# A store's wait moved past a stage's end, and two items ahead of the bias products in the next attention's lead

## The chip, the cores and the metric

The kernel runs on the 8 NeuronCores of one Trainium2 chip, cores 0 to 3 on one die and 4 to 7 on the other. Every core runs the same program on its own share of the tokens, and no core talks to another. The metric is the device time of the slowest core in microseconds, lower is better; the median of several executions is given. Engines are named as the profile names them: PE is TensorE's matrix products (PEld its weight loads), DVE is VectorE, ACT is ScalarE, POOL is GpSimd, SP is SyncE, which here only issues transfers.

## What is computed

A residual network with four blocks, each followed by a layer norm without weights:

```python
x = layernorm(x + attention0(x))      # 16 heads of 16, rotary q and k, full softmax over 2048 tokens
x = layernorm(x + tree_ffn(x))        # 255 sigmoid gates -> 256 leaf probabilities -> leaf values
x = layernorm(x + attention1(x))      # 16 heads of 16, causal, with relative keys and relative values
x = layernorm(x + small_ffn(x))       # 64 features, each through its own 16 hidden units

# attention1, the part that matters here
att = einsum('bhtd,bhsd->bhts', q, k) * scale + einsum('bhtd,tsd->bhts', q, rk)   # rk = embk[t - s]
att = softmax(where(causal, att, -inf))
y   = einsum('bhts,bhsd->bhtd', att, v) + einsum('bhts,tsd->bhtd', att, rv)
```

x has 2 batches of 2048 tokens with 256 channels. Four cores share a batch. Each core makes all keys and values of its batch; in the second attention it answers only for 4 of the 16 token tiles.

## The kernel before

Five stages follow one another, each a block of its own with one program for each engine: `a_` (qkv_stage: projections, rotation, q and k split into three bf16 parts and stored to the DRAM tensor QKS), `b_` (full_attention_stage), `m_` (middle_stage: norm, tree, second projections), `f_` (relative_attention_stage) and `g_` (the end). At the end of a block all engines meet: each drains, tells the others, and goes on only when all have come. In the profile these instructions have line 88 at the end of `a_` and line 1422 at the end of `m_`. Within a block the order on each engine is written out by hand, and semaphores are the only tie between engines.

**The seam from `a_` to `b_`.** The first stage has eight work items, K0 Q0 K1 K2 K3 Q1 Q2 Q3 (four blocks of 512 tokens for keys and for queries). For each, ScalarE writes three parts into one of three PARTS buffers; SP's `store(j)` (L118) sends it to QKS with two transfers, and `load(j)` (L126) waits for that store and loads the stack of the first head quad back, into KS_first or into QS_first0 to 2, six transfers for a query block. SP ends with `store(Q3)` and, at L156, a wait until it has landed. VectorE meanwhile takes maxima of the first scores (L413) and ends with an addition (L447) of a folded bias. PARTS and other buffers of `a_` are given back at the end of the block, and `b_` puts its own buffers (QS3, MT, MX1 and others) there.

**The start of `b_`.** A unit is one query block of one head quad; 16 units. Its row maxima must be known before its exponentials. So `b_` begins with a lead: 16 items on TensorE (max_products, L496) and VectorE (L824), eight for unit 0 and eight for unit 1. After the ninth item VectorE closes unit 0 (NEG, L833), Pool splits it (L641 to L645), TensorE turns it (L680), ScalarE copies it (L787) and SP and ScalarE send it as two rows into the query stack (`store_rows`, L592; L801). Then the scores (L697), exponentials (L808) and values (L707) run. SP's queue in `b_` is: wait for Pool's three fills (L631 to L633), `store_rows(0)`, then for each unit u `load_queries(u + 3)`, at u = 0 also the keys of quad 1 and all weights, and `store_rows(u + 1)`. Query block 2 of quad 0 is not among them, since `a_` has loaded it.

**The lead of `f_`.** The second attention works in four head quads u with four query tiles t each. Its lead, for quad 0, is a list of items: for each t an `l` item (four 128-column products, VectorE L1345), four `b` items (a band of 256 + 128 columns, one for each head, VectorE L1350 adds the relative bias and takes the maximum), for t = 3 four `s` items (L1343), at last `m` (the maxima turned and split). After each tile's `b` items VectorE makes NEG (L1356), Pool MR (L1169 to L1173), and ScalarE `probs(0, t)`, four exponentials of the band (L1296). Items cycle through three PSUM banks, so TensorE is at most three items ahead of VectorE. Beside them stands `rows_ahead(t)`: the products of queries and relative keys for quad 1, four products of 256 columns (bias_products, L965) into a bank of pST, copied by ScalarE (L1303) to RB; SP stores RB to DRAM (`keep_bias`, L980) and later loads it as a band (`fetch_bias`, L986). TensorE in the kernel before makes rows_ahead(0) and (1) first, then the items; rows_ahead(2) and (3) come behind the last `b` item of tiles 1 and 2. ScalarE's order is rows 0, rows 1, probs 0, probs 1, rows 2, probs 2, rows 3, probs 3. Behind the lead the steps run: scores (L1181, L1239), exponentials and copies (L1320, L1323), values (L1250), with the items of the next quad between them. The first step that needs the maxima of quad 0 waits for two rows that Pool sends (`store_rows`, L1156).

Of the kernel before, what the change touches and what calls it, by code (L numbers as in the profile page):

```python
# [61 lines left out]
def qkv_stage(nc, sem, pre, ident, VR, BCV, src, QKS, first):  # L62
# [13 lines left out]
    x_loaded, t_loaded = ([sem(pre + f"{name}_loaded{i}") for i in range(UNITS)] for name in ("x", "t"))  # L76
    stored = [sem(pre + f"stored{i}") for i in range(3)]
    early_ready, early_taken = sem(pre + "early_ready"), sem(pre + "early_taken")
    k_loaded = lambda c: sem(f"b_k_chunk{c}" if c < UNITS - 1 else "b_k_loaded0")
    early = [(t, p, chunk) for chunk in range(EARLY_CHUNKS) for t in range(QUAD) for p in range(2)]  # L80

    K0, Q0, K1, K2, K3, Q1, Q2, Q3 = range(8)
# [5 lines left out]
    with ExitStack() as c:  # L88
# [15 lines left out]
        def _(sp):  # L104
# [13 lines left out]
            def store(j):  # L118
                part, blk = WORK[j]
                sp.wait_ge(lo_ready, j + 1)  # L120
                for e in range(2):
                    dst = QKS[side(j), :, e * P:(e + 1) * P, cols(blk)]
                    sp.dma_start(dst.rearrange("s f t -> f s t"), PARTS[j % 3][:, :, e, :]).then_inc(stored[j % 3], 16)

# [26 lines left out]
            sp.dma_start(BC[:, :], src["bc"].partition_broadcast(P)).then_inc(fold_loaded, 16)  # L151
            for j in (K1, K2, K3, Q1, Q2):
                store(j)
                load(j)
            store(Q3)
            sp.wait_ge(stored[Q3 % 3], 32 * (Q3 // 3 + 1))  # L156

# [327 lines left out]
def load_query_stack(eng, QS, QKS, quad, I, loaded):  # L485

    for high in range(2):
        for row, src in stack_parts(QKS[0], SPLIT_Q, half_heads(quad, high), slice(I * BLK, (I + 1) * BLK)):
            eng.dma_start(QS[stack_rows(row, high), 2 * high:2 * high + 2, :], src).then_inc(loaded, 16)
# [19 lines left out]
def full_attention_stage(nc, sem, pre, ident, AO, QKS, VR, first, finished, X, BIAS, fetch, fetched, mask, wt, WG, WL):  # L509
# [16 lines left out]
    q_loaded = [sem(pre + f"q_loaded{i}") for i in range(4)]  # L526
    k_loaded = [sem(pre + f"k_loaded{i}") for i in range(2)]
    S_TILES, ST_BANKS, PTS = 2, 3, 4
    units = [(quad, I) for quad in range(NQUAD) for I in range(UNITS)]
# [23 lines left out]
    with ExitStack() as c:  # L553
# [23 lines left out]
        def _(sp):  # L577

            def load_queries(u):
                quad, I = units[u]  # L580
                if u >= 4:
                    sp.wait_ge(st_ready, after_unit(u - 4))
                load_query_stack(sp, QS[u % 4], QKS, quad, I, q_loaded[u % 4])

# [7 lines left out]
            def store_rows(u):  # L592
                sp.wait_ge(st_taken, place["m", u] + 1)
                for high in range(2 if u else 1):
                    for part in range(2):
                        row = part if high else SROWS + part
                        sp.dma_start(QS[u % 4][row:row + 1, 2 * high:2 * high + 2, :], MT[16 * part + 8 * high:16 * part + 8 * high + 8, :]).then_inc(m_loaded, 16)

            sp.wait_ge(set_up, 3)
            store_rows(0)  # L600
            for u in range(NU):
                if u + 3 < NU:
                    load_queries(u + 3)
# [10 lines left out]
        def _(pool):  # L614

            def relative_rows():
# [9 lines left out]
                for i in range(3):  # L626
                    pool.wait_ge(st_ready, after_unit(NU - 4 + i))
                    pool.memset(first["QS"][i][MASK_ROW:MASK_ROW + 1, :, :], 1.0).then_inc(row_ones, 1)
                    pool.wait_ge(row_ones, i + 2)

            pool.memset(QS[3][0:32, 2:4, :], 0.0).then_inc(set_up, 1)  # L631
            pool.memset(KS[1][0:32, 2:4, :], 1.0).then_inc(set_up, 1)
# [140 lines left out]
        def _(act):  # L773
# [16 lines left out]
            def take_out(u):  # L790
# [4 lines left out]
                nc.scalar.activation(OC[u % 2][:, :], pST[n % ST_BANKS][:, :], ACT.Copy).then_inc(st_taken, 1)  # L795

            take_max(0)
            act.wait_ge(set_up, 3)
# [18 lines left out]
        def _(dve):  # L817
# [90 lines left out]

            for item in lead:
                do_item(item)  # L910
            for s in range(NS):
# [77 lines left out]
def relative_attention_stage(nc, sem, pre, ident, AO, QQ, KK, VR, RS, PS, first, finished, fetch, fetched):  # L989
# [58 lines left out]
    with ExitStack() as c:  # L1048
# [130 lines left out]
        def _(pe):  # L1179
# [81 lines left out]
            pe.wait_ge(q_loaded[1], 16 * STACK_LOADS)  # L1261
            rows_ahead(0)
            rows_ahead(1)
            for item in lead:
                do_item(item)
                if item[0] == "b" and item[2:] in ((1, 3), (2, 3)):
                    rows_ahead(item[2] + 1)
# [903 lines left out]
```

## Time and profile before

| | us |
|---|---|
| median of 3 runs | 1144.31 |
| lowest, highest of them | 1142.03, 1249.72 |
| the profiled execution | 1142.47 |
| its longest span (core 0) | 1140.7 |
| spans of the other cores | 1133.0 to 1139.2 |

The profile shows one execution with all eight cores; its page is that of the slowest, core 0. A span runs from a core's first to its last instruction, the profiled time has 1.8 us around it. Times in the rows are us from the start of the core's own span. "PEclk" is TensorE's granted clock as a share of 2.4 GHz. A line of the timeline gives start, duration, engine, line, operation, target and sources, shapes and count of what was merged into it, and in brackets how long the engine had been idle and what ended that.

### The profile page before, as it was taken

To read this page: it belongs to the slowest core of one execution; us is meant where nothing else is said; L and a number is where in the kernel's file an instruction comes from. 1 tells how busy PE (TensorE), PEld (TensorE's weight loads), DVE (VectorE), ACT (ScalarE), POOL (GpSimd) and SP (SyncE) were. 2 spreads that over 40 slices of the span, in tenths; PEclk is the share of its full clock that TensorE was granted. 3 is DMA by queue.
4 is the path that set the end of the run, shared out by engine and by line. 5 is a ranking of instruction groups with operands and counts; after the bars stand their busy time and mean duration, and the time that the engine had idled before them with its cause. 6 is when DMAs were issued, how large, how long until landed. Compare 5 with 4: busy or idle time off the path is not lost. (4 is left out here: it accounts for less than half of the span.)

```text
span 1140.7 us, 17768 instructions; the slowest of 8 cores (1133.0 to 1140.7 us)
## 1 busy us (share of the span) xinstructions
PE 1042.1 (91%) x6396; PEld 395.3 (35%) x6474; DVE 894.3 (78%) x1319; ACT 810.1 (71%) x1555; POOL 152.8 (13%) x356
## 2 busy tenths in 40 slices
PE   6877999999999999999999999998898879999882
PEld 3431222222222222222222222233677535565451
DVE  4798888888888988988889888843688878777215
ACT  3423888888888888888888888886355258778764
POOL 4011400000000000000000000160387410000001
PEclk9996999999999999999999999999899859999986
DMA  7645200003000003000000000000205899998400
GB/s 205 160 145 138 87 14 15 2 15 70 1 15 16 1 15 71 1 15 15 1 15 15 1 1 1 1 2 13 64 1 153 241 260 254 286 268 250 111 28 19
DMA packets 75318, 85.12 MB, mean 75 GB/s; under 512 B 8439, under 2 KB 71383, under 8 KB 74456
## 3 DMA queue, kind: packets, MB, share of 16 engines
q1 hardware_dynamic: 74654, 83.42, 26.7%
q8 instruction: 52, 0.85, 0.3%
q10 hardware_dynamic: 320, 0.53, 0.2%
q14 instruction: 36, 0.29, 0.1%
q0 software_dynamic: 256, 0.03, 0.0%
HBM read 51.92 MB, written 31.72 MB: 73 GB/s over the span
## 5 line engine op out<-in xcount | busy, mean ns | idle before, releaser
L808 ACT ACTIVATE b_PT<-b_pST 128x512 f32<-128x512 f32 x1024 | 555.5, 598 | 124.6 <-PE b_pST L697 96.7
L824 DVE TENSOR_REDUCE b_MX<-b_pS 128x2 f32<-128x1024 f32 x256 | 302.2, 1221 | 38.4 <-PE b_pS L496 38.4
L824 DVE TENSOR_REDUCE MX_first<-b_pS 128x2 f32<-128x1024 f32 x232 | 273.7, 1221 | 33.3 <-PE b_pS L496 33.3
L707 PE MATMUL b_pO<-b_PT,VR 128*32 128x512 f32 x2048 | 273.5, 606 | 6.6 <-ACT b_PT L808 0.4
L697 PE MATMUL b_pST<-QS_first,KS_first 98*128 98x512 bf16 (+1 forms) x712 | 218.1, 387 | 0.3 <-ACT b_PT L808 0.3
L697 PEld LDWEIGHTS b_pST<-QS_first,KS_first 98*128 98x128 bf16 (+1 forms) x768 | 59.2, 97 | 236.3 <-ACT b_PT L808 170.4
L496 PE MATMUL b_pS<-KS_first,QS_first 64*128 64x512 bf16 x720 | 116.4, 393 | 15.0 <-ACT b_PT L808 5.4
L641 POOL CAST b_NHI<-b_NEG 128x16 bf16<-128x16 f32 x16 | 3.2, 198 | 595.1 <-DVE b_NEG L833 593.2
L707 PEld LDWEIGHTS b_pO<-b_PT,VR 128*32 128x32 f32 x2048 | 40.7, 108 | 107.5 <-issue 106.3
L1320 ACT ACTIVATE f_PT<-f_pST 128x256 f32<-128x256 f32 (+1 forms) x112 | 52.4, 477 | 30.7 <-PE f_pST L1239 30.5
L697 PE MATMUL b_pST<-b_QS,KS_first 98*128 98x512 bf16 (+1 forms) x237 | 72.6, 384 | 0.2
L1323 ACT ACTIVATE f_PT<-f_pST 128x768 f32<-128x768 f32 (+3 forms) x104 | 63.8, 634 | 4.6 <-PE f_pST L1181 4.5
L1343 DVE TENSOR_REDUCE FMX<-f_pS 128x1 f32<-128x512 f32 x76 | 50.1, 688 | 10.4 <-PE f_pS L975 9.5
L496 PEld LDWEIGHTS b_pS<-KS_first,QS_first 64*128 64x128 bf16 x720 | 32.0, 93 | 73.6 <-issue 34.9
L1250 PE MATMUL f_pO<-f_PT,VR 128*32 128x128 f32 (+3 forms) x512 | 48.0, 447 | 0.2 <-ACT f_OT L1288 0.2
L697 PEld LDWEIGHTS b_pST<-b_QS,KS_first 98*128 98x128 bf16 (+1 forms) x256 | 20.9, 97 | 78.1 <-ACT b_PT L808 58.8
L332 ACT ACTIVATE a_PARTS<-a_pair 128x1024 bf16<-128x1024 f32 x24 | 23.8, 1024 | 30.6 <-DVE a_pair L407 19.1
L496 PE MATMUL b_pS<-KS_first,b_QS 64*128 64x512 bf16 x256 | 40.0, 384 | 2.4 <-ACT b_PT L808 2.0
L413 DVE TENSOR_REDUCE MX_first<-a_pair 128x2 f32<-128x1024 f32 x24 | 28.2, 1219 | 3.9 <-PE a_pair L496 3.9
L1366 DVE RECIPROCAL f_REC<-f_pS 128x16 f32<-128x16 f32 x4 | 1.0, 258 | 37.3 <-PE f_pS L1214 37.2
L1181 PE MATMUL f_pST<-QS_first,KS_first 99*128 99x384 bf16 (+3 forms) x104 | 25.0, 282 | 1.9 <-ACT f_PT L1323 1.1
L1525 POOL TENSOR_SCALAR m_TMP<-m_DEV,m_VAR 128x1 f32<-128x1 f32 x72 | 26.3, 371 | 2.5
(252 smaller groups left out, 1223.3 us busy)
## 6 DMA issues: line engine op xcount, KB each, us to landing
f_REL<-PS SPq DMA_DIRECT2D x16, 512.0 KB, 8.8
QKS<-a_PARTS SPq DMA_DIRECT2D x16, 384.0 KB, 3.5
BD_first<-RS SPq DMA_DIRECT2D x8, 768.0 KB, 6.7
RS<-f_RB SPq DMA_DIRECT2D x12, 512.0 KB, 10.1
f_BD<-RS SPq DMA_DIRECT2D x8, 768.0 KB, 8.3
PS<-BD_first SPq DMA_DIRECT2D x16, 320.0 KB, 10.7
PS<-f_BD SPq DMA_DIRECT2D x16, 320.0 KB, 7.7
QS_first<-QKS SPq DMA_DIRECT2D x72, 64.0 KB, 2.0
```

The lines of the kernel that those rows point to most:

```text
L413: nc.vector.tensor_reduce(max_part(first["MX"][0], *early[i]), item_bank(i)[:, :, :], AX_X, ALU.max).then_inc(early_taken, 1)
L496: ins = nc.tensor.matmul(bank[:, e, :], QS[rows, h, t * P:(t + 1) * P], KS[rows, h, chunk * BLK:(chunk + 1) * BLK], start=True, stop=True, ...
L697: nc.tensor.matmul(bank[:, :], KS[u // UNITS % 2][rows, h, j * P:(j + 1) * P], QS[u % 4][rows, h, :], start=True, stop=True).then_inc(st_r ...
L707: ins = nc.tensor.matmul(pO[DP * h:DP * (h + 1), :], value_weights(VR, j, u // UNITS * QUAD + h), PT[s % PTS][:, h, :], start=(j == 0), st ...
L808: nc.scalar.activation(PT[s % PTS][:, h, :], pST[n % ST_BANKS][:, :], ACT.Exp).then_inc(st_taken, 1)
L824: nc.vector.tensor_reduce(max_part(MX[u % 2], t, p, chunk), pS[n % S_TILES][:, :, :], AX_X, ALU.max).then_inc(item_taken, 1)
L1181: return nc.tensor.matmul(out, stationary, moving, start=True, stop=True)
L1250: ins = nc.tensor.matmul(pO[DP * h:DP * (h + 1), lo * P:BLK], w, PT[s % PTS][:, h, lo * P:BLK], start=(s == first_step[u]), stop=(s == las ...
L1320: nc.scalar.activation(PT[s % PTS][:, 2 * hh:2 * hh + 2, cols], pST[hh][:, :, cols], ACT.Copy).then_inc(exp_done, 1)
L1323: nc.scalar.activation(PT[s % PTS][:, 2 * hh:2 * hh + 2, cols], pST[hh][:, :, cols], ACT.Exp).then_inc(exp_done, 1)
L1343: nc.vector.tensor_reduce(MX[t][:, h, 2 - cc:3 - cc], bank[:, :], AX_X, ALU.max).then_inc(item_taken, 1)
L1525: nc.gpsimd.tensor_scalar(TMP[:, i:i + 1], column(DEV, i), column(DEV, i), column(VAR, i), ALU.mult, ALU.mult).then_inc(rooted[s], 1)
```

## The change

In `a_`, the stores of Q2 and Q3 count on two new semaphores `last_stored`; SP no longer loads query block 2 there and no longer waits for Q3's store. In `b_`, SP loads query blocks 2 and 3 first of all, each behind its `last_stored`; Pool waits for both ahead of its fills, ScalarE ahead of its first copy, VectorE ahead of the ninth item. In `f_`, TensorE makes the first two lead items ahead of rows_ahead(0) and the next three ahead of rows_ahead(1).

```diff
 (qkv_stage, SP)
+    last_stored = [sem(f"b_last_stored{i}") for i in range(2)]
             def store(j):
...
+                done = stored[j % 3] if j < Q2 else last_stored[j - Q2]
...
-                    sp.dma_start(dst..., PARTS[j % 3][:, :, e, :]).then_inc(stored[j % 3], 16)
+                    sp.dma_start(dst..., PARTS[j % 3][:, :, e, :]).then_inc(done, 16)
...
-            for j in (K1, K2, K3, Q1, Q2):
+            for j in (K1, K2, K3, Q1):
                 store(j)
                 load(j)
+            store(Q2)
             store(Q3)
-            sp.wait_ge(stored[Q3 % 3], 32 * (Q3 // 3 + 1))
 (full_attention_stage, SP)
             def load_queries(u):
...
+                if u < 4:
+                    sp.wait_ge(last_stored[u - 2], 32)
                 load_query_stack(sp, QS[u % 4], QKS, quad, I, q_loaded[u % 4])
...
+            load_queries(2)
+            load_queries(3)
             sp.wait_ge(set_up, 3)
             store_rows(0)
             for u in range(NU):
-                if u + 3 < NU:
+                if 0 < u < NU - 3:
                     load_queries(u + 3)
 (POOL)
+            for done in last_stored:
+                pool.wait_ge(done, 32)
             pool.memset(QS[3][0:32, 2:4, :], 0.0).then_inc(set_up, 1)
 (ACT)
+            for done in last_stored:
+                act.wait_ge(done, 32)
             take_max(0)
 (DVE)
             for item in lead:
+                if item[1] == 1 and number[item] == last_of(0) + 1:
+                    for done in last_stored:
+                        dve.wait_ge(done, 32)
                 do_item(item)
 (relative_attention_stage, PE)
             pe.wait_ge(q_loaded[1], 16 * STACK_LOADS)
-            rows_ahead(0)
-            rows_ahead(1)
-            for item in lead:
+            for i, item in enumerate(lead):
                 do_item(item)
+                if i in (1, 4):
+                    rows_ahead(i // 4)
                 if item[0] == "b" and item[2:] in ((1, 3), (2, 3)):
                     rows_ahead(item[2] + 1)
```

## Rows read from the trace of the kernel before

**Rows 1.** The page: busy shares by engine, and TensorE's granted clock in 40 slices
```profile
PE 1042.1 (91%) x6396; PEld 395.3 (35%) x6474; DVE 894.3 (78%) x1319; ACT 810.1 (71%) x1555; POOL 152.8 (13%) x356
...
PEclk9996999999999999999999999999899859999986
```

**Rows 2.** The view of the cores: span and mean granted clock
```profile
core 0: 1140.7 us, clock 0.958
core 1: 1139.2 us, clock 0.959
```

**Rows 3.** Line 88 on core 0: durations ns, first and last start us
```profile
L88 SPq DRAIN  x1: 7/7/7, 81.0 to 81.0; - x1
L88 DVEq DRAIN  x1: 458/458/458, 81.7 to 81.7; - x1
...
L88 DVEq EVENT_SEMAPHORE  x1: 21/21/21, 82.3 to 82.3; - x1
```

**Rows 4.** Line 88 on core 1
```profile
L88 SPq DRAIN  x1: 7/7/7, 83.5 to 83.5; - x1
```

**Rows 5.** Timeline of core 0, start of the second attention
```profile
916.80 1.86 PE L965 MATMUL f_pST<-ES,QS_first 96*128 96x256 bf16 x8 [2.05 <-PEq L1422]
...
918.46 3.82 PE L1181 MATMUL f_pS<-KS_first,QS_first 97*128 97x128 bf16 x20
...
919.13 0.69 DVE L1345 TENSOR_REDUCE FMX<-f_pS 128x4 f32<-128x512 f32 x1 [2.65 <-PE f_pS L1181]
...
919.74 0.55 DVE L1350 CUSTOM_DVE_ANT_0 BD_first<-f_pS,BD_first 128x384 f32<-128x384 f32 x1
919.80 1.28 ACT L1296 ACT_TABLE_LOAD   x1
...
920.21 0.55 DVE L1350 CUSTOM_DVE_ANT_0 BD_first<-f_pS,BD_first 128x384 f32<-128x384 f32 x1
...
921.84 0.68 DVE L1345 TENSOR_REDUCE FMX<-f_pS 128x4 f32<-128x512 f32 x1
```

**Rows 6.** Timeline of core 0, end of that lead
```profile
934.02 2.13 ACT L1296 ACTIVATE BD_first<-BD_first,f_MR 128x384 f32<-128x384 f32 x4 [2.11 <-POOL f_MR L1173]
...
936.29 0.66 PE L1239 MATMUL f_pST<-ident,BD_first 128*128 128x128 f32 x2 [1.79 <-ACT BD_first L1296]
...
944.02 0.59 PE L1181 MATMUL f_pST<-QS_first,KS_first 99*128 99x512 bf16 x2 [0.67 <-DMA QS_first<-f_MT]
```

**Rows 7.** Timeline of core 0, lead of the first attention
```profile
86.81 3.51 POOL L633 MEMSET KS_first<- 2x4096 bf16 x1
...
92.04 1.22 DVE L824 TENSOR_REDUCE b_MX<-b_pS 128x2 f32<-128x1024 f32 x1
...
95.12 1.54 SPq L597 DMA_DIRECT2D QS_first<-b_MT  x2
...
96.71 3.15 SPq L489 DMA_DIRECT2D b_QS<-QKS  x6
...
100.53 1.03 PE L697 MATMUL b_pST<-QS_first,KS_first 98*128 98x512 bf16 x2
```

**Rows 8.** The first band of quad 1: issue, use, and us to landing
```profile
926.57 0.78 SPq L986 DMA_DIRECT2D f_BD<-RS  x1
...
938.17 0.56 DVE L1350 CUSTOM_DVE_ANT_0 f_BD<-f_pS,f_BD 128x384 f32<-128x384 f32 x1
...
f_BD<-RS SPq DMA_DIRECT2D x1, 768.0 KB, 7.7
```

**Rows 9.** Stretches of core 0: busy PE, PEld, DVE, ACT, POOL; clock, DMA share, GB/s
```profile
934.00:940.00 6.00, 4.08 (x25) 3.08 (x29) 2.88 (x10) 3.62 (x8) 1.21 (x2) 0.50 1.08 313
940.00:946.00 6.00, 5.33 (x49) 2.88 (x49) 4.59 (x10) 4.04 (x9) 0.59 (x3) 0.80 1.10 266
```

**Rows 10.** Landing of the two row transfers of L1156, cores 0 and 3
```profile
DMA to landing us min/median/max: 6.4/6.9/7.4
...
DMA to landing us min/median/max: 5.4/5.7/5.9
```

More of the change, by code:

```diff
@@ L120, in store @@
                 sp.wait_ge(lo_ready, j + 1)
+                done = stored[j % 3] if j < Q2 else last_stored[j - Q2]
                 for e in range(2):
                     dst = QKS[side(j), :, e * P:(e + 1) * P, cols(blk)]
-                    sp.dma_start(dst.rearrange("s f t -> f s t"), PARTS[j % 3][:, :, e, :]).then_inc(stored[j % 3], 16)
+                    sp.dma_start(dst.rearrange("s f t -> f s t"), PARTS[j % 3][:, :, e, :]).then_inc(done, 16)
             def load(j):
@@ L527, in full_attention_stage @@
     k_loaded = [sem(pre + f"k_loaded{i}") for i in range(2)]
+    last_stored = [sem(pre + f"last_stored{i}") for i in range(2)]
     S_TILES, ST_BANKS, PTS = 2, 3, 4
```

## The prediction

> **What bounds the kernel now.** The page comes first. TensorE is busy for 91% of the span [rows 1], so most of the time is set by the products of the first attention and of the second. No edit here removes or adds a product, so only the places where TensorE is not the bound can give anything. The page's clock line [rows 1] has low digits at such places: slice 4 of 40 (the seam between the first stage and the first attention) and slices 32 and 33 (the seam between the middle stage and the second attention). These are the two places that the diff touches.
>
> The view of the cores comes second. Core 0 ends last at 1140.7 us, core 1 at 1139.2 [rows 2], the others before them. The time is that of the slowest core, so an edit is worth what it gives core 0, or core 1 once core 0 has won more than 1.5 us.
>
> The third view is the end of the first stage, where all engines meet (the instructions of line 88). On core 0 SP's drain, which stands behind its wait for the last store, is at 81.0; VectorE's drain begins at 81.7 and lasts 0.46, and VectorE is let go at 82.3 [rows 3]. So on core 0 the seam waits for VectorE's last work, the last maxima and then the addition of L447, and the store had landed about 1.1 us before. On core 1 SP's drain comes only at 83.5 [rows 4], and if VectorE is done there at about the same time as on core 0, the store is the last thing on that core. The seam by itself is cheap: from the end of VectorE's drain at 82.16 to 82.3 on core 0.
>
> The fourth view is the timeline of the second attention's lead on core 0 [rows 5]. TensorE's first eight products (L965, rows_ahead(0) and rows_ahead(1)) start at 916.80, the first lead item at 918.46, and VectorE's first reduction at 919.13, after 2.65 us of idleness. From there VectorE goes from item to item at the pace of its own instructions (919.13, 919.74, 920.21). At the lead's end ScalarE's last four exponentials start at 934.02 and take 2.13 us, after 2.11 us of waiting for Pool's MR, which follows VectorE's NEG; TensorE's first step at 936.29 waits for the exponentials [rows 6]. So the lead's length is set by VectorE, and VectorE starts late because TensorE does something else first.
>
> **First edit: the wait on the last stores.** The wait moves from the seam to the next stage, to SP, Pool, ScalarE and VectorE. On core 0 SP is no longer late, but it was not late before: gain 0. On core 1 the gain is 83.5 - 82.3 = 1.2 us (bounds 0 and 1.2).
>
> Each wait's new place needs its cover. Pool stands before its three fills, which end at 86.81 + 3.51 = 90.32, while the first thing that needs them is SP's row store at 95.12 [rows 7]: 4.8 us of cover, and the stores have landed by 81.0 on core 0 and 83.5 on core 1. VectorE stands before the ninth item, which starts at 92.04 [rows 7], ScalarE before the copy that feeds the rows of 95.12: both 8 us or more behind the landing. What is left is the cost of a satisfied wait on VectorE, which bounds this lead: a semaphore instruction there takes 0.021 us [rows 3], two of them 0.04, and the bounds are 0 (it passes while the engine is still busy) and 0.1. I take 0.
>
> **The moved loads.** The six transfers of query block 2 leave the first stage, and those of block 3 leave the place behind store_rows(0); all twelve are now issued at the seam. One block takes SP 3.15 us to issue [rows 7], so twelve take some 6.3 us, from 82.3 to 88.6. That is before SP's wait for Pool's fills ends (90.3) and before the rows at 95.12, so nothing queued behind them on SP (rows, keys of quad 1, the weights) becomes later. Keys and weights are issued about 3.2 us earlier, at 96.7 instead of 99.9. Nobody waits for them there: TensorE's first score at 100.53 follows the lead's last item with no wait named [rows 7], and block 2 is wanted only two units later. Gain 0. Without the cover of Pool's fills, rows issued by more than the present distance of 5.4 us to the scores too late would move the scores one for one; SP would have to be held to 95.12 for the first of it.
>
> At this seam the Trainium skill (DMA: Bandwidth & Descriptors, Latency and other measured facts) puts the fixed cost of a transfer at about 2 us, mostly the receipt. By it the dropped wait would give up to 2 us, and the sum would be 1139.5 us; core 0's rows show the receipt done before VectorE is, and that time would be one of case (b) below.
>
> **Second edit: items before the bias products.** On core 0 the eight products of L965 take 918.46 - 916.80 = 1.66 us, 0.21 each for 256 columns; so a 128-column product is taken as 0.105 and a band item (256 and 128 columns) as 0.32. The l item's first product comes 0.67 before VectorE starts on it (918.46, 919.13), its last one thus 0.67 - 3 x 0.105 = 0.35 before [rows 5]. The granted clock is 5 tenths in the whole of slice 33, 912.6 to 941.1 [rows 1], that is 1.2 GHz, so these prices hold for the new order too.
>
> Now the new order. The l item starts at 916.80, VectorE at 917.47, which is 1.66 earlier. VectorE's spacing is 0.61 from l to the first band item, 0.47 from band to band, and 0.68 from the last band item through NEG to the next l (921.84 - 919.74 less three times 0.47) [rows 5]. Band item 0 is issued at 917.22 and is ready in time; VectorE takes it at 918.08 and is free at 918.55. But rows_ahead(0) stands in between on TensorE, four products, 0.85 us: band item 1 starts at 918.39, its second product at 918.60, so VectorE can have it at 918.95. It stalls 0.40 us. Items 2 and 3 go at 919.42 and 919.89. TensorE is done with item 3 at about 919.35, then rows_ahead(1) takes it to 920.20, and the second l item is ready at 920.20 + 0.67 = 920.87, while VectorE is free at 919.89 + 0.68 = 920.57: another 0.30. So the second l item starts at 920.87 instead of 921.84. Of 1.66 us, 0.70 is given back, and **0.97 us** is left. From there the order of the lead is the old one.
>
> ScalarE has room for it. Its two copies of rows end where the table load starts, at 919.80 [rows 5]; each takes about 1 us. Behind the later products they end at some 919.7 and 921.5, and the table load (1.28) at 922.8. That can hold back the first probs only. The last one takes the full 0.97, as ScalarE idles 2.11 us ahead of it [rows 6].
>
> SP issues the two RS stores 0.8 and 1.7 us later than now, as the copies end so much later. The first band load of quad 1 that follows them is issued at 926.57 and landed 7.7 us later, at 934.3; VectorE wants it at 938.17 [rows 8], then at 937.2. The slack of 2.9 us covers the 1.7. The same holds for the keys of quad 1, wanted by the same items.
>
> **The sum** on core 0: 0 (seam) + 0 (loads, waits) - 0.97 (lead) = -0.97. The profiled execution took 1142.47 us with a span of 1140.7, so 1142.47 - 0.97 = **1141.5 us**. The median of the runs shown is 1144.31 and the lowest 1142.03, so the profiled one lies near the low end.
>
> **Rivals.** (a) The mask rows hold the gain. At 944.02 TensorE waits 0.67 us for the transfer QS_first<-f_MT [rows 6]. The DMA share in 934 to 940 is 1.08 [rows 9]: all sixteen engines are full of SP's transfers. Pool's two row transfers take 6.4 and 7.4 us to land in it [rows 10]. If the rows come out when that backlog lets them and not so long after their issue, the 0.97 us turns into a longer wait at this place, and the time is 1142.5. For it: the same two took 5.4 and 5.9 us on core 3 [rows 10], so something other than their 4 KB sets their landing; against it: that backlog itself follows ScalarE's exponentials, which come 0.7 to 1 us earlier. The Trainium skill (same page, Issuing engines are not separate DMA queues) says that transfers of all issuing engines interleave on the same sixteen; by that rule it would be this case. The trace agrees as far as the latency goes.
>
> (b) The seam counts after all. Cores 0 and 1 are only 1.5 us apart at the end. If in another execution the slowest core is one that the store holds, it wins up to 1.2 us more: 1142.47 - 0.97 - 1.2 = 1140.3. With no stall behind the rows_ahead products, the lead would give 1.66 and the time 1139.6.
>
> (c) Slower: the clock comes back late. The mean clock of 940 to 946 is 0.80 [rows 9], so 0.4 of these 6 us, until about 942.4, are at the lower level, 6.1 us after the first step's start. The forecast lets this point move with the first step. If it stays at 942.4, the 0.97 us won are spent at half speed and give only 0.5. If the clock returns d later than 942.4, TensorE loses d / 2, so it decides from d = 1.0, a return at 943.4. If it returns only at 946, the loss is 1.8 - 0.5 = 1.3: 1143.8 us. For it: nothing in the program ties the return to the first step, and the stretch at the lower level is long already; against: nothing in the new order makes TensorE idler. The Trainium skill (TensorE: Matmul & The Clock Gate, What's actually happening) has activity release the throttle; by that rule earlier dense work means an earlier return, and the forecast stands.
>
> **How the numbers follow.** Forecast 0.45, (a) 0.2, (b) 0.15, (c) 0.2. Upward I add the distance of the shown median to the profiled time, 1.8: 1143.8 + 1.8 = 1145.6; downward the lowest run was 0.4 below it: 1139.6 - 0.4 = 1139.2. The range is 1139.0 to 1145.6. 2% of this kernel is 23 us, about what a measurement can tell from no change; no case comes near it: within 0.98, faster 0.01, slower 0.01.
>
> **What would show it.** Seam: SP's drain ahead of VectorE's on all eight cores. Lead: VectorE's first item 0.67 us after TensorE's first product and not 2.3; idle stretches of 0.4 and 0.3 us before band item 1 and the second l item; the first step 18.5 us behind TensorE's first product instead of 19.5. For (a): the wait at QS_first<-f_MT grown from 0.7 to 1.6. For (c): the mean clock of the six us behind the first step. Wrong would be a lead that is not shorter, or a wait of VectorE for f_BD.

## The result, and the profile after

| | before, us | after, us |
|---|---|---|
| median of 6 runs each, same chip | 1143.17 | 1137.89 |
| lowest, highest | 1140.25, 1284.81 | 1136.44, 1241.37 |
| the profiled execution | 1142.47 | 1136.88 |
| its spans, mean of the eight cores | 1135.8 | 1131.9 |

The ratio is 0.9965, with an interval of 0.9951 to 0.9978: 4.0 us faster (2.5 to 5.6). By the 2% bound this is no change, as forecast. In us it is four times the forecast, and the median lies 1.1 us below the range's low end. The highest time of the changed kernel is an execution in which the cores of one die ran at a lower granted clock (0.86 against 0.96); the ratio leaves such executions of both kernels out.

The page of the changed kernel, which answers to [rows 1], and the view of its cores, which answers to [rows 2]:

```profile
span 1135.1 us, 17850 instructions; the slowest of 8 cores (1129.7 to 1135.1 us)
PE 1053.2 (93%) x6474; PEld 395.4 (35%) x6474; DVE 893.5 (79%) x1319; ACT 810.0 (71%) x1555; POOL 152.6 (13%) x356
...
PEclk9997999999999999999999999999899869999986
...
core 0: 1129.9 us, clock 0.965
core 1: 1132.6 us, clock 0.966
core 3: 1134.8 us, clock 0.958
core 6: 1135.1 us, clock 0.961
```

VectorE, ScalarE and Pool are busy for the same time as before. (TensorE's record of before lacks 78 of 6474 products, so its 1042 against 1053 us shows no difference of work.) The gain is in idle time. Cores 0 and 1, the slowest before, are so no longer; core 6 ends last.

To find the time I cut each core's timeline at marks that both kernels have. Mean of eight cores, with the lowest and highest, in us:

| stretch | before | after |
|---|---|---|
| start to the end of the last addition of L447 (first stage) | 78.3 (75.6-82.2) | 76.5 (75.4-77.6) |
| from there to Pool's first fill of the first attention (the seam) | 0.7 (0.3-1.5) | 0.4 (0.3-0.4) |
| first exponential of unit 0 to that of unit 1 | 43.9 (43.3-45.4) | 43.3 (42.5-43.8) |
| second attention: first product to first step (the lead) | 19.5 (all) | 18.4 (18.2-18.5) |
| first step to the first step that needs the rows of maxima | 7.4 (6.3-8.2) | 7.3 (5.9-8.2) |

The prediction calls the last of these the mask rows; here that step is the masked step. The first line of the table, 1.8 us, I don't put down to the change: over the ten profiled executions of this pair and of the first two groups of experiments below it lies anywhere from 76.5 to 78.8, both ends are kernels with the changed first stage, and the means of the four with the old first stage (77.6) and the six with the new (77.7) are alike. So 1.8 of the 3.9 us between the two profiled executions are luck of this pair. The other lines are tested below.

The seam on core 1, line 89, which answers to [rows 4]; then the same line on core 6:

```profile
L89 SPq DRAIN  x1: 102/102/102, 72.5 to 72.5; - x1
L89 DVEq DRAIN  x1: 464/464/464, 77.0 to 77.0; - x1
```

```profile
L89 SPq DRAIN  x1: 137/137/137, 71.9 to 71.9; - x1
L89 DVEq DRAIN  x1: 461/461/461, 76.4 to 76.4; - x1
```

SP is out of the first stage 4.5 us before VectorE on both.

The lead on core 3, as the timeline has it (answers to [rows 5], and below the dots to [rows 6]):

```profile
911.34 0.91 PE L1195 MATMUL f_pS<-KS_first,QS_first 97*128 97x128 bf16 x6 [2.05 <-PEq L1436]
911.96 0.69 DVE L1359 TENSOR_REDUCE FMX<-f_pS 128x4 f32<-128x512 f32 x1 [0.94 <-PE f_pS L1195]
912.03 1.06 PE L979 MATMUL f_pST<-ES,QS_first 96*128 96x256 bf16 x4
...
912.57 0.55 DVE L1364 CUSTOM_DVE_ANT_0 BD_first<-f_pS,BD_first 128x384 f32<-128x384 f32 x1
...
913.45 0.56 DVE L1364 CUSTOM_DVE_ANT_0 BD_first<-f_pS,BD_first 128x384 f32<-128x384 f32 x1 [0.33 <-PE f_pS L1195]
...
915.37 0.69 DVE L1359 TENSOR_REDUCE FMX<-f_pS 128x4 f32<-128x512 f32 x1 [0.20 <-PE f_pS L1195]
915.99 1.28 ACT L1310 ACT_TABLE_LOAD   x1
...
927.55 2.13 ACT L1310 ACTIVATE BD_first<-BD_first,f_MR 128x384 f32<-128x384 f32 x4 [2.29 <-POOL f_MR L1187]
929.83 0.66 PE L1253 MATMUL f_pST<-ident,BD_first 128*128 128x128 f32 x2 [1.79 <-ACT BD_first L1310]
937.99 0.59 PE L1195 MATMUL f_pST<-QS_first,KS_first 99*128 99x512 bf16 x2 [2.38 <-DMA QS_first<-f_MT]
```

VectorE starts 0.62 us behind TensorE's first product instead of 2.33. It is then held ahead of the second band item, which comes 0.88 us behind the first instead of 0.47, and ahead of the second l item, which comes 1.92 us behind the second band item instead of 1.63 [rows 5]. That is 0.41 + 0.29 = 0.70 us given back of 1.71. (The idle times in brackets, 0.33 and 0.20, are smaller: they leave out part of the longer spacing.) The first step comes 929.83 - 911.34 = 18.49 us behind the first product, against 19.49.

Behind the first step two things changed that cancel. The windows have the same distance to the first step as those of [rows 9] (the first begins 2.29 us ahead of it; same columns):

```profile
927.54:933.54 6.00, 4.08 (x29) 3.11 (x29) 3.01 (x10) 3.63 (x8) 1.21 (x2) 0.54 1.09 306
933.54:939.54 6.00, 3.62 (x46) 2.02 (x38) 3.68 (x9) 3.68 (x8) 0.58 (x3) 1.00 1.08 320
```

The granted clock of the second window is 1.00, on seven of the eight cores; before it was 0.78 to 0.90 on all eight. Full level thus begins 3.2 us after the first step on core 3 (8% of the first window are at it). In the kernel before it began 6.1 us after it on core 0 and 4.9 to 5.7 us after it on the other seven. But TensorE, further along by then, ran into the mask rows: core 3 waits 2.38 us for QS_first<-f_MT, and the mean of that wait over the cores went from 0.8 to 1.4 us. So the masked step stands where it stood, 7.3 to 7.4 us behind the first step on the mean.

### The profile page after: what moved, and what is told of

Same layout as the page of the kernel before. It is cut to its first block and busy times, and to the rows that moved or that the text cites. A ratio compares the mean times of both kernels' runs of the same rounds, so it can differ in the third digit from the quotient of the medians.

```text
span 1135.1 us, 17850 instructions; the slowest of 8 cores (1129.7 to 1135.1 us)
## 1 busy us (share of the span) xinstructions
PE 1053.2 (93%) x6474; PEld 395.4 (35%) x6474; DVE 893.5 (79%) x1319; ACT 810.0 (71%) x1555; POOL 152.6 (13%) x356
## 5 line engine op out<-in xcount | busy, mean ns | idle before, releaser
L706 PE MATMUL b_pST<-QS_first,KS_first 98*128 98x512 bf16 (+1 forms) x768 | 234.3, 387 | 0.0
L706 PE MATMUL b_pST<-b_QS,KS_first 98*128 98x512 bf16 (+1 forms) x256 | 78.5, 384 | 0.3
```

The costliest lines, as they stand in the source:

```text
L706: nc.tensor.matmul(bank[:, :], KS[u // UNITS % 2][rows, h, j * P:(j + 1) * P], QS[u % 4][rows, h, :], start=True, stop=True).then_inc(st_r ...
```

## The experiments

Each kernel was timed beside the kernel before on the same chip, in three groups of four kernels. "Core mean" is the mean of the eight spans, averaged over the executions that the ratio uses; its standard error is 0.15 to 0.6 us in the first two groups, and I use it where parts of a microsecond matter. All kernels of the third group, the kernel before too, ran some 12 us longer than in the first two. On the cores that made it so the granted clock was lower in the first stage and at the start of the first attention (core 0 of row0_first: 0.81 from 40 to 60 us and 0.72 from 95 to 140, where core 0 of the changed kernel has 1.00 and 0.97). These kernels are compared with each other only, and their core means, with errors of 1 to 2 us, are left out.

| kernel | median, us | before, us | ratio (interval) | core mean against before |
|---|---|---|---|---|
| lead_alone | 1142.86 | 1145.14 | 0.9992 (0.9959-1.0025) | 1136.3 / 1137.4 |
| store_alone | 1142.13 | 1145.14 | 0.9981 (0.9963-1.0000) | 1135.7 / 1137.4 |
| wait_back | 1140.48 | 1145.14 | 0.9971 (0.9956-0.9987) | 1134.8 / 1137.4 |
| adds_later | 1146.61 | 1145.14 | 1.0001 (0.9966-1.0037) | 1137.7 / 1137.4 |
| after_again | 1142.41 | 1144.84 | 0.9966 (0.9943-0.9989) | 1134.7 / 1137.8 |
| fetch_late | 1141.38 | 1144.84 | 0.9984 (0.9953-1.0015) | 1136.2 / 1137.8 |
| q3_early | 1145.42 | 1144.84 | 0.9998 (0.9976-1.0019) | 1136.9 / 1137.8 |
| rows_later | 1146.42 | 1144.84 | 1.0015 (0.9999-1.0031) | 1139.2 / 1137.8 |
| after_third | 1155.01 | 1156.88 | 0.9978 (0.9963-0.9993) | |
| row0_first | 1156.72 | 1156.88 | 0.9992 (0.9982-1.0002) | |
| act_turns | 1159.47 | 1156.88 | 1.0012 (0.9997-1.0028) | |
| table_first | 1155.91 | 1156.88 | 0.9984 (0.9973-0.9996) | |

### The halves

**lead_alone**: the kernel before with the new order in the lead alone.

```diff
 pe.wait_ge(q_loaded[1], 16 * STACK_LOADS)
-rows_ahead(0)
-rows_ahead(1)
-for item in lead:
+for i, item in enumerate(lead):
     do_item(item)
+    if i in (1, 4):
+        rows_ahead(i // 4)
```

> Only the second edit: two lead items of the second attention ahead of rows_ahead(0), three more ahead of rows_ahead(1); the first stage and the first attention as before. Theory A (the lead is worth what its item chain says, 1.0 us on a core whose clock is at the lower level, 1.3 where it is at the higher): first step 18.2 to 18.5 us behind TensorE's first product instead of 19.5, and the time 1.0 to 1.3 us below the kernel before. Rival B (the mask rows or the clock give it back later): lead shorter by 1 us, time unchanged within 0.3 us. Rival C (the lead accounts for nearly all of the 4 us): time 3 to 5 us lower.

**store_alone**: the changed kernel with the old order in the lead (the same lines the other way round).

> Only the first edit: the last stores' wait and the loads of query blocks 2 and 3 moved; the lead of the second attention as before. Theory A (two things were hidden behind it: the seam's wait for the store, up to 1.3 us on a core, and Pool's 16 bias additions, which wait for the weights' fetch and hold the maxima of unit 1, up to 2.5 us on a core): the time 2 to 3.5 us below before, the seam 0.3 to 0.4 us on all cores, TensorE's wait at the turned maxima of unit 1 gone on all cores. Rival B (as the prediction had it, 0 to 1.2 us): at most 1.2 us. Rival C: the 4 us are the lead's, 0 here.

The lead alone shortens the lead to 18.2-18.5 us on all cores and takes 1.1 us off the core mean. The first stage's edit alone leaves the lead at 19.5 and takes 1.7 us off, where 2 to 3.5 were expected before it ran and the prediction had none on core 0. 1.1 + 1.7 = 2.8, with standard errors of 0.7 and 0.4, and the two together gave 2.6 (wait_back, which as the next test shows keeps nearly all of both) and 3.1 (after_again): the halves add, within those errors. In the ratio of the slowest cores lead_alone can't be told from no change. So the prediction's lead is right by its timeline, and by the core means more than half of the gain comes from the part it had at nothing.

The clock goes with the lead: in lead_alone five cores have 1.00 in the second of the two windows above and three 0.78; in store_alone all eight have 0.78 to 0.89.

### The seam: the wait, or what stands in SP's queue

**wait_back**: the changed kernel with the wait put back at the end of the first stage, the loads staying moved.

```diff
 store(Q2)
 store(Q3)
+sp.wait_ge(last_stored[Q3 - Q2], 32)
```

> The changed kernel with the wait for the store of Q3 put back at the end of the first stage; the loads of query block 2 stay in the next stage. Theory A (what made the store late was SP's queue: six loads of block 2 behind the landing of Q2's store; with them gone the store of Q3 is issued at once and lands before VectorE is done): same time as the changed kernel within 0.3 us, seam 0.3 to 0.5 us. Rival B (the wait itself costs): seam 0.8 to 1.5 us on half of the cores, time 0.5 to 1.2 us above the changed kernel.

With the wait in its old place the seam is 0.3 to 0.5 us on all cores, and the time is as good as the changed kernel's. Line 89 of core 1, then the nearest case, core 6:

```profile
L89 SPq DRAIN  x1: 32/32/32, 75.0 to 75.0; - x1
L89 DVEq DRAIN  x1: 464/464/464, 76.4 to 76.4; - x1
```

```profile
L89 DVEq DRAIN  x1: 464/464/464, 79.3 to 79.3; - x1
L89 SPq DRAIN  x1: 61/61/61, 79.9 to 79.9; - x1
```

In the kernel before the store was last on four of the eight cores. Core 1 is one: VectorE's drain there begins at 81.8 and takes 0.46, and SP's follows only at 83.5 [rows 4].

```profile
L88 DVEq DRAIN  x1: 458/458/458, 81.8 to 81.8; - x1
```

What made the wait cost something is seen in SP's timeline on core 1, first of the kernel before, then of the changed one:

```profile
76.00 2.92 SPq L489 DMA_DIRECT2D QS_first<-QKS  x6
78.97 1.17 SPq L123 DMA_DIRECT2D QKS<-a_PARTS  x2
```

```profile
71.61 0.89 SPq L125 DMA_DIRECT2D QKS<-a_PARTS  x2
77.74 3.78 SPq L491 DMA_DIRECT2D QS_first<-QKS  x6
```

Before, load(Q2) stood between the last two stores. Its six loads of query block 2 first waited on SP for Q2's store to land, then took 2.92 us to issue, and only then was Q3's store issued, at 78.97, to land by 83.5 [rows 4]. Without the loads in front the same store goes at 71.61, which is 5.8 us ahead of the end of the last addition of L447 (77.4) instead of 3.2 (82.2). The store was late through what stood in front of it in SP's queue; the wait passed that on to the seam. Moving the loads is thus enough. No kernel moved the wait and left the loads, so whether moving the wait alone would have been enough too is not shown.

### The hidden chain behind the first seam

Unit 0 of the first attention is 0.5 us shorter on the mean (43.87 to 43.34), and 45.4 us, the longest, is gone. Core 4 of before shows why. The view of waits (total idle, times, longest), and the timeline:

```profile
PE b_pST L680 <- POOL b_MR L645: 4.1, 2, 2.5
...
108.57 0.91 SPq L608 DMA_DIRECT2D X<-L_attn_x  x1
...
136.22 0.20 POOL L641 CAST b_NHI<-b_NEG 128x16 bf16<-128x16 f32 x1
137.12 0.27 PE L680 MATMUL b_pST<-ident,b_MR 128*32 128x128 f32 x1 [2.54 <-POOL b_MR L645]
```

Pool adds the bias to X in unit 0, sixteen additions in 11.00 us, as soon as the fetch of X has landed; here they run from 125.15 to 136.15. The next thing in Pool's queue is MR of unit 1, and TensorE turns that before it goes on. SP issues that fetch last of twelve, behind the loads of block 3. The fetch is late, Pool is late, TensorE stands 2.5 us. Of the 4.1 us, 1.5 is the wait of the lead, which all cores have. The same on core 4 of the changed kernel:

```profile
PE b_pST L689 <- POOL b_MR L654: 1.5, 1, 1.5
...
100.85 0.97 SPq L615 DMA_DIRECT2D X<-L_attn_x  x1
116.14 11.03 POOL L659 TENSOR_TENSOR X<-X,BCV 128x256 f32<-128x256 f32 x16 [28.13 <-DMA X<-L_attn_x]
131.34 0.20 POOL L650 CAST b_NHI<-b_NEG 128x16 bf16<-128x16 f32 x1 [4.17 <-issue]
132.25 0.27 PE L689 MATMUL b_pST<-ident,b_MR 128*32 128x128 f32 x1
```

Pool is idle for 4.17 us ahead of its MR: there is slack now. In the kernel before four of eight cores had more than the 1.5 us (2.0, 2.9, 4.1, 3.0), core 0, whose rows the prediction reads, had not. In the changed one none has.

**adds_later**: the kernel before, with the additions behind MR of unit 1 instead of MR of unit 0.

```diff
-if u == 0:
-    pool.wait_ge(max_ready, 1)
+if u == 1:
+    pool.wait_ge(max_ready, 2)
     pool.wait_ge(fetched, 16 * len(fetch))
```

> The kernel before, with Pool's 16 bias additions placed behind the maxima of unit 1 instead of ahead of them; nothing else. Theory A (these additions, late because the fetch of X lands late, hold TensorE at the turn of unit 1's maxima): from the first exponential to the first of unit 1 43.0 us at most on all cores instead of 43.3 to 45.4, time 1 to 2.5 us below before. Rival B (the extra time of unit 0 comes from something else, such as the clock): 43.3 to 45.4 as before, same time.

**fetch_late**: the changed kernel with the loads of block 3 put back behind the row stores, which puts the fetch back as well.

```diff
 load_queries(2)
-load_queries(3)
 sp.wait_ge(set_up, 3)
 store_rows(0)
+load_queries(3)
```

> The changed kernel with one line moved: SP loads query block 3 behind store_rows(0) again, so keys and the weights' fetch are issued 3 us later than in the changed kernel, as before. Theory A (the earlier fetch is what frees Pool): from the first exponential to the first of unit 1 43.3 to 46 us again on several cores, with TensorE waiting for Pool's MR at the turn of unit 1's maxima; seam still 0.4 us; the time 1 to 2.5 us above the changed kernel. Rival B (the removed wait at the seam or the moved block 2 did it): same as the changed kernel within 0.3 us.

**q3_early**: the kernel before with only the loads of block 3 taken forward, ahead of the wait for the fills.

```diff
+load_queries(3)
 sp.wait_ge(set_up, 3)
 store_rows(0)
 for u in range(NU):
-    if u + 3 < NU:
+    if 0 < u < NU - 3:
         load_queries(u + 3)
```

> The kernel before with one line moved: SP loads query block 3 before it waits for Pool's fills, so keys and fetch are issued 3 us earlier; first stage with its wait and lead of the second attention as before. Theory A: from the first exponential to the first of unit 1 42.5 to 43.8 us on all cores without a wait for Pool's MR, seam still up to 1.5 us on some cores, first step 19.5 us behind the lead's first product; time 1 to 2.5 us below before. Rival B: same as before.

**after_again**: the changed kernel once more, beside these.

> The changed kernel itself once more, beside the others of this call. Theory A (seam 0.4 us, Pool's late additions up to 3.7 us on a core, lead 1.0 to 1.3): 2.5 to 3 us below before as a mean over the cores, some 4 us for the slowest core, which is the one that Pool held longest; same as the kernel with the wait put back (1140.5 us median). Rival B (the first comparison was a lucky one): 1 to 1.5 us below before.

Unit 0 in us, mean of eight cores and longest: after_again 43.3 and 44.2, q3_early 43.3 and 43.8, adds_later 43.2 and 43.6, against fetch_late 44.6 and 48.5, and lead_alone, whose fetch is late too, 44.4 and 47.4. fetch_late on core 3, waits and timeline:

```profile
PE b_pST L689 <- POOL b_MR L654: 5.8, 2, 4.3
...
126.80 11.00 POOL L659 TENSOR_TENSOR X<-X,BCV 128x256 f32<-128x256 f32 x16 [35.39 <-DMA X<-L_attn_x]
137.86 0.20 POOL L650 CAST b_NHI<-b_NEG 128x16 bf16<-128x16 f32 x1
138.76 0.27 PE L689 MATMUL b_pST<-ident,b_MR 128*32 128x128 f32 x1 [4.26 <-POOL b_MR L654]
```

So the chain is shown from both sides: moving the fetch back brings the wait back, and moving either the fetch or the additions takes it away. Its size in the total is less sure. fetch_late is 1.5 us above after_again in the core mean (1136.2, 1134.7; standard error 0.5), and its unit 0 is 1.3 us longer; but the ratios of the slowest cores overlap (0.9984 and 0.9966). q3_early is 0.9 us below the kernel before in the core mean (error 0.6) and not below it in the time of the slowest core, where 1 to 2.5 us were expected: its seam struck two cores, as told below. adds_later is a miss in the total. Its unit 0 is short on every core, but its core mean, 1137.7 with an error of 0.6, is not below the kernel before; its seam is as before (0.3 to 1.3), and its middle stage is 127.0 us long against 125.4 before, but so is store_alone's (126.9), which was faster. Why the total didn't follow stays open.

q3_early also turned up how bad the old seam can be. On cores 6 and 7 it was 6.5 and 6.2 us. Core 6, line 88 and SP's timeline:

```profile
L88 DVEq DRAIN  x1: 456/456/456, 77.9 to 77.9; - x1
L88 SPq DRAIN  x1: 7/7/7, 84.6 to 84.6; - x1
```

```profile
75.38 2.92 SPq L489 DMA_DIRECT2D QS_first<-QKS  x6
78.34 1.75 SPq L123 DMA_DIRECT2D QKS<-a_PARTS  x2
```

The first stage there is the old one. The last store is issued once VectorE has nearly ended, and takes 4.5 us from the end of its issue to the drain. Those two cores were this execution's slowest by 4.5 us, 1143.0 and 1143.5 against at most 1138.5. That is what the prediction's bound of 1.2 us for the seam missed. Of the 32 cores profiled with the old first stage (before, lead_alone, adds_later, q3_early) these two had a seam of more than 6 us and no other one above 1.6; such a stall is rare and long, and it picks the core that sets the time.

Taken over the profiled executions of the first two groups and the pair, the parts add up better than in the pair alone. The seam was 1.0 us on the mean of those 32 cores and 0.4 with the new first stage. Unit 0 was 44.3 us where the fetch is late and the additions are early (before, lead_alone, fetch_late) and 43.2 in the seven others. With 1.1 for the lead that is 0.6 + 1.1 + 1.1 = 2.8 us, against 2.6 and 3.1 in the core means. It is an average over few executions, and the seam's part leans on q3_early.

### The order within the lead

**rows_later**: the changed kernel with TensorE's rows_ahead spread behind lead items 5, 9, 12 and 15, and ScalarE's copies and probs in turns.

```diff
-                if i in (1, 4):
-                    rows_ahead(i // 4)
-                if item[0] == "b" and item[2:] in ((1, 3), (2, 3)):
-                    rows_ahead(item[2] + 1)
+                if i in (5, 9, 12, 15):
+                    rows_ahead((5, 9, 12, 15).index(i))
...
+            for t in range(4):
+                rows_ahead(t)
+                probs(0, t)
```

> The changed kernel with rows_ahead(0) to (3) behind lead items 5, 9, 12 and 15 instead of 1, 4, 9 and 14, and ScalarE taking turns rows t, probs t. TensorE is then up to three items ahead of VectorE when a rows_ahead comes. Theory A (the 0.70 us that VectorE idles ahead of band item 1 and the second l item is given back only because TensorE has no lead there): first step 0.4 to 0.6 us earlier than in the changed kernel, 17.7 to 18.0 us behind the first product, and the time lower by as much, less than a comparison can tell. Rival B (the later stores of quad 1's bias rows hold VectorE at the first band of quad 1): the same lead, but VectorE idle for f_BD, time as the changed kernel or above.

**act_turns**: the changed kernel with ScalarE's half of that edit alone.

> The changed kernel, TensorE as it is, but ScalarE's order in the lead rows t, probs t in turn, so that the second copy of bias rows comes behind the first four exponentials. Theory A (what made the kernel with later rows slower is the later store of the bias rows of quad 1 in SP's queue, with keys, bands and probabilities behind it on full transfer engines): second RS store 3 us later, the stretch from the first masked step to the end stage 1 to 4 us longer than the 163 us of the changed kernel, the time above the changed kernel by as much, VectorE waiting for the store of RB in the steps. Rival B (that kernel was slow through TensorE's later products): stretch 163 us, same time.

rows_later should have won back the two stalls and have a lead of 17.7 to 18.0 us; it has 18.5, as before the edit. The two stalls are gone (on core 3 the second l item comes 2.71 us behind the first, as in the kernel before, and not 3.41), but VectorE is held later in the lead instead, behind each of the later products. The stretch from the first masked step to the next stage grew from 163.0 (after_again) to 166.8 us, and VectorE waits for RS and for its bands. Waits on core 3 (rows_later), SP's timeline there, and waits on core 0 (act_turns):

```profile
DVE f_RB L1347 <- DMA RS<-f_RB: 9.6, 4, 6.4
DVE f_BD L1357 <- DMA f_BD<-RS: 4.4, 3, 2.7
```

```profile
918.54 4.86 SPq L994 DMA_DIRECT2D RS<-f_RB  x2
923.45 2.08 SPq L973 DMA_DIRECT2D KS_first<-KK  x3
```

```profile
DVE f_RB L1349 <- DMA RS<-f_RB: 5.6, 4, 1.9
PE f_pST L1195 <- DMA QS_first<-f_MT: 3.2, 1, 3.2
```

VectorE's wait for RS is there in the changed kernel too, so one core's line says little. The means over the eight cores are 6.7 us in rows_later, 5.2 in act_turns, 3.6 in after_again and 3.0 in after_third; those of the wait for f_BD are 3.4, 1.3, 0.3 and 0. Four cores of rows_later also kept the clock low for longer: 0.50 to 0.74 in the second window, where the changed kernel has 1.00. act_turns lengthens the way to the masked step from 7.1 (after_third) to 8.1 us on the mean, but the stretch behind it only from 163.3 to 163.9, where 1 to 4 us were expected. So ScalarE's order alone makes the kernel slower than after_third (ratios 1.0012 and 0.9978), and most of rows_later's longer stretch it does not explain; how much of that is due to TensorE's later products is not shown. The prediction's slack of 2.9 us for the band of quad 1 holds for a delay of 1.7 us, with a mean wait for f_BD of 0.3 us or less in the three profiles of the changed kernel, and not for these later ones.

**after_third**: the changed kernel, beside the last four.

> The changed kernel beside the three others of this call, as their reference. 0.9965 of before, 3 to 4 us below.

**row0_first**: the changed kernel with the first rows_ahead put back ahead of the lead.

```diff
+rows_ahead(0)
 for i, item in enumerate(lead):
     do_item(item)
-    if i in (1, 4):
-        rows_ahead(i // 4)
+    if i == 4:
+        rows_ahead(1)
```

> The changed kernel with rows_ahead(0) ahead of all lead items again and rows_ahead(1) behind item 4 as in the change: half of the reordering. The item arithmetic (products of 0.21 and 0.105 us, three banks, VectorE's own pace) gives: VectorE's first item 0.85 us later than in the change, one stall of 0.3 us before the second l item, so a lead 0.5 us longer than the change's and 0.5 us shorter than before: first step 19.0 us behind TensorE's first product where the clock is at the lower level. Rival (the stalls are not those two): 18.5 or 19.5. Time: within 0.5 us of the changed kernel.

**table_first**: the changed kernel with the exponential's table loaded by a dummy activation ahead of the copies, and the second rows_ahead two items later.

```diff
+WARM = sb("WARM", [P, 1])
...
-if i in (1, 4):
-    rows_ahead(i // 4)
+if i in (1, 6):
+    rows_ahead(i // 6)
...
+nc.scalar.activation(WARM[:, :], ident[:, 0:1], ACT.Exp)
 rows_ahead(0)
```

> The changed kernel with rows_ahead(1) behind lead item 6 instead of 4, and one exponential of a single column ahead of ScalarE's first copy in the second attention, so that the table load of 1.28 us falls into its idle time. The item arithmetic gives no stall before the second l item: first step 0.3 us earlier than in the change (18.2 us at the lower clock). ScalarE's copies end 0.9 us later than in the change, but its first exponentials come no later, as the table is there; SP's second RS store 0.9 us later. Theory A: lead 0.3 us shorter, time lower by 0.3 us or equal. Rival B (even 0.9 us on the RS stores costs in the steps, as in the kernel with later rows): time 1 us or more above the changed kernel.

row0_first has a lead of 19.0 us on all cores, half way, and a second window at 0.80 to 0.84 on all cores, as with the old order. table_first has 18.3 us and a time that can't be told from after_third's (1155.91, 1155.01). So in the change, row0_first and table_first the length of the lead follows the prediction's arithmetic (in rows_later it does not), while the early clock comes with the order of the change and of table_first and not with the lead of 19.0. No kernel here beats the changed one.

## Why the prediction was right, and where it was wrong

- **The lead, -0.97 us: right, with its terms.** Measured -1.00 on core 3: an earlier start of VectorE by 1.71 (1.66 forecast), and 0.41 and 0.29 given back at the two stalls (0.40 and 0.30 forecast). On the three cores with 18.2 us it is 1.3.
- **"So on core 0 the seam waits for VectorE's last work ... gain 0": right for core 0 of that trace and wrong as a term of the sum.** The lateness of the store differs from core to core and from execution to execution. Over eight cores the seam cost 0.7 us on the mean before (1.0 over four executions) and 0.4 after, once 6.5, and in that execution (q3_early) the two cores that such a stall hit were the slowest. The bound of 1.2 us was core 1's number taken for a limit. The prediction also saw only the wait, and not why the store was late: six loads stood ahead of it, and wait_back shows that moving them is enough with the wait in its old place.
- **"Nobody waits for them there ... Gain 0": the step that failed.** It asked only who waits for the keys and the query blocks. The fetch of X stands behind them in the same queue, and Pool, then TensorE, stand behind the fetch. On core 0 that chain had slack, on four other cores it had none; 0.5 us of the core mean came from it in the profiled pair, 1.3 to 1.5 in after_again against fetch_late. The rows that show it were in the trace of the kernel before, on cores that the prediction does not read.
- **Rival (a), the mask rows hold the gain: half right.** The wait grew from 0.8 to 1.4 us on the mean, as (a) said, and to 2.4 on core 3. Yet the gain was kept, since the rows came out as much earlier as the lead ended. What they did hold is the gain of the clock.
- **Rival (c), the clock comes back late: wrong in sign.** It came back sooner, counted from the first step. The Trainium skill (TensorE: Matmul & The Clock Gate, What's actually happening) has activity release the throttle, and the windows of this pair agree in direction: 1.00 on seven cores against 0.78 to 0.90.
- **Rival (b), the seam counts after all: right in kind**, with a chance of 0.15 for what turned out to be part of the result.
- **The sign of being wrong, a wait of VectorE for f_BD:** none in the profile after. It does appear in after_again (1.8 us on one core) and lead_alone (up to 1.7), but also with the old lead, 0.8 us on core 7 of the kernel before and 2.6 on one core of store_alone, so it isn't tied to the new order. The wait for RS, which the prediction doesn't have, was 0.7 us on the mean before and 2.4 after.
- **The range.** Its low end came from the lead without stalls and the seam's 1.2 us on one core. The median was 1137.89. Two things are missing from the sum, the fetch and a seam that can be rare and long; each is a stall that strikes single cores, so an average gain of 2.6 to 3.1 us shows as 3.3 to 4.0 in the slowest. That last difference is within the intervals and is argued, not shown. Of the 2.6 to 3.1, the stretches of the profiled pair name about 2.0 (lead 1.1, unit 0 0.5, seam 0.35), the averages over more executions 2.8, as told above.

## What to carry to other kernels

Where the time is that of the slowest of many cores, read a seam on every core before you call a wait free: a stall that is absent on the slowest core of one execution can be what makes another core slowest in the next. Where issues are moved ahead in a queue, follow each transfer behind them in that queue to its last reader, the slow bulk fetch too, and from there to what that reader does next. And when a store is found late, look at what stands ahead of it in the issuing queue before you blame the wait behind it.

## What the runs showed of the hardware

- A reordering that moves dense work by half a microsecond can go with an earlier return of the clock: with leads of 19.5 and 19.0 us the six us that begin 3.7 us after the first step had a mean granted clock of 0.78 to 0.90 on every core, with the order of the change 1.00 on most. The length alone does not decide it. In the six kernels profiled with that order and ScalarE's old one, the cores that still had 0.77 to 0.80 (10 of 48) are all among those with a lead of 18.2 us, and none among those with 18.5; and rows_later, with 18.5 us, has 0.50 to 0.74 on four cores. Why is open.
- From the end of its issue the last query store, two transfers of 384 KB, took 3.1 us to land in one execution (core 1 of wait_back: issued 70.98 to 71.87, drain at 75.0), 3.4 on core 1 of before and 4.5 on core 6 of q3_early. The Trainium skill (DMA: Bandwidth & Descriptors, Latency and other measured facts) has a fixed cost of about 2 us; all three rows lie above it, but they hold the moving of the bytes as well.
- The table load is 1.28 us, and ScalarE's first exponential follows at once. The Trainium skill (ScalarE: Activation LUTs, What ACT_TABLE_LOAD costs) adds a drain of about 1.38 us to its 1283 ns; the load agrees, the drain shows in no row here: on core 3 of the changed kernel the copy ahead of the load ends at 914.94 + 1.02 = 915.96, the load runs from 915.99 to 917.27, and the exponential starts at 917.28. In table_first, core 0:

```profile
927.67 1.28 ACT L1320 ACT_TABLE_LOAD   x1 [13.21 <-PEq L1438]
928.96 0.20 ACT L1320 ACTIVATE f_WARM<-ident 128x1 f32<-128x1 f32 x1
```
